# A per-expert bias moves from a VectorE addition on 128 partitions to a 3-row bf16 matmul in the same PSUM accumulation

## The diff under test

The biases of the 8 experts are no longer broadcast to 128 partitions as float32 (1 MB written by the DMA) but to 3 partitions. Between turns 2 and 3 of the second pass VectorE splits them, in two halves of 1024 values, into three bf16 parts held in the space of the weights w1, with w2r as scratch. The loop over the turns of that pass becomes two loops, 0 to 2 and 3 to 47. In the last stage each slot gets one more matmul, a 3x128 matrix of ones by the 3x256 parts of its expert's bias, into the same accumulation; VectorE's addition of the bias, with its read of the expert's number and its semaphore, goes, and the multiply-add reads PSUM directly.

```diff
+        fbd = w1[0:3].rearrange("p a h c -> p (a h c)").bitcast(BF16).rearrange("p (e c) -> p e c", e=NE)
...
+        fbd_f, fbd_t = late[0:3, 0:NE * C], w2r[0:3].rearrange("p h c -> p (h c)").bitcast(BF16)
...
-        bd_all = Gf[:, OB_SLOTS * C:(OB_SLOTS + NE) * C].rearrange("p (e c) -> p e c", c=C)
...
+            def split(line_step, parts, left, t):
+                for n in range(2):
+                    line_step(e.tensor_copy(t, left))
+                    line_step(e.scalar_tensor_tensor(left, t, minus[:, n:n + 1], left, ALU.mult, ALU.add))
+                for to, of in parts:
+                    line_step(e.tensor_copy(to, of))
...
             one_hots(0, 2, ITEMS_2, 0, 1)
-            with e.Fori(0, TILES - 1) as i:
+            with e.Fori(0, SPLIT_AT) as i:
+                turn2(i)
+            e.wait_ge(d_fbd, 16)
+            for n in range(2):
+                a = slice(n * (NE * C // 2), (n + 1) * (NE * C // 2))
+                split(step, [(fbd.rearrange("p e c -> p (e c)")[:, a], fbd_f[:, a])], fbd_f[:, a], fbd_t)
+            e.sem_inc(s_fbd, 1)
+            with e.Fori(SPLIT_AT, TILES - 1) as i:
                 turn2(i)
...
             def result(i, u, turn, round_):
-                ex = e.value_load(et[0:1, bass.ds(i, 1)], min_val=0, max_val=NE - 1)
                 PY.wait(e, "y", i)
-                VO.wait(e, "o", i, 2)
-                hold(e)
-                VY.done(e.tensor_tensor((m_s, m_t)[u % 2][:], (B6, FT)[u % 2][:, 0:C],
-                                        bd_all[:, bass.ds(ex, 1), :].rearrange("p a c -> p (a c)"), ALU.add), "yb")
-                VY.wait(e, "yb", i)
...
-                VO.done(e.scalar_tensor_tensor(o_sb[:, u % OB_SLOTS, :], (m_s, m_t)[u % 2][:],
+                VO.done(e.scalar_tensor_tensor(o_sb[:, u % OB_SLOTS, :], (B6, FT)[u % 2][:, 0:C],
                                                prob_s[:, bass.ds(i, 1)], RB[:, u, HID:HROW], ALU.mult, ALU.add), "o")
-            e.wait_ge(d_fbd, 16)
...
-            e.dma_start(bd_all.rearrange("p e c -> p (e c)"), w["fbd"].rearrange("e c -> (e c)").partition_broadcast(P)
-                        ).then_inc(d_fbd, 16)
+            e.dma_start(fbd_f, w["fbd"].rearrange("e c -> (e c)").partition_broadcast(3)).then_inc(d_fbd, 16)
...
             e.wait_ge(d_wd, X_IN + 16 * NE)
+            e.wait_ge(s_fbd, 1)
...
-                    ins = e.matmul(acc, (HT, HT2)[u % 2][:, j, :], wd[:, bass.ds(ex, 1), j, :].rearrange("p a c -> p (a c)"),
-                                   start=(j == 0), stop=(j == HJ - 1))
-                PY.done(ins, "y")
+                    e.matmul(acc, (HT, HT2)[u % 2][:, j, :], wd[:, bass.ds(ex, 1), j, :].rearrange("p a c -> p (a c)"),
+                             start=(j == 0), stop=False)
+                PY.done(e.matmul(acc, ones3[:], fbd[:, bass.ds(ex, 1), :].rearrange("p a c -> p (a c)"),
+                                 start=False, stop=True), "y")
```

More of the change, by code:

```diff
@@ L44 @@
 NO_ROW = 1 << 20
+SPLIT_AT = 3
 RB_SLOTS = 8
@@ L456, in build @@
         s_prob, PROB_BASE = s_tab, 1
-        s_perm = sem("s_perm")
+        s_perm, s_fbd = sem("s_perm"), sem("s_fbd")
         assert RING2 - RING == RB_SLOTS
@@ L471, in build @@
         VO = Line(sem, "v_out", ["o"], 2)
-        VY = Line(sem, "v_biased", ["yb"])
         AT = Line(sem, "a_tailT", ["e0"], 2)
```

## The program it belongs to

```python
H = jax.nn.gelu(xf @ W1 + b1, approximate=False)          # 6250 x 1024
probs = jax.nn.softmax((H @ Wg + bg) / TEMP, axis=-1)      # 8 experts
assign = jnp.argmax(probs, axis=-1)
for e in range(Wd.shape[0]):
    y = H @ Wd[e] + bd[e]                                  # Wd[e] 1024 x 256, bd[e] 256
    sel = (assign == e)[:, None]
    out = out + jnp.where(sel, probs[:, e:e + 1] * y, 0.0)
```

## The kernel as it stood

| | before |
|---|---|
| median of 3 runs | 2358.46 us (2355.1 to 2358.74) |
| the profiled execution, its own time | 2358.74 us |
| its span in the profile | 2356.9 us |
| PE busy | 1892.7 us, 80% |
| DVE busy | 1157.8 us, 49% |
| POOL busy | 1684.1 us, 71% |
| mean granted TensorE clock | 0.896 of full speed |

### Its profile

One profiled execution on the slowest core, in us unless ns is written; L12 is line 12 of the kernel. 1 busy time (PEld: TensorE's weight loads), 2 busy tenths in 40 slices (PEclk: granted clock), 3 DMA queues, 4 the chain that ended last, 5 costly groups with the idle time before them and its releaser, 6 DMA issues.

```text
span 2356.9 us, 54725 instructions
## 1 busy us (share of the span) xinstructions
PE 1892.7 (80%) x9485; PEld 1169.5 (50%) x9486; DVE 1157.8 (49%) x3262; ACT 545.3 (23%) x1242; POOL 1684.1 (71%) x1781
## 2 busy tenths in 40 slices
PE   3799999878788878875999999988876553569998
PEld 2356555544455555552554444444433221248887
DVE  8545544443477777774444444444432221263333
ACT  6434444333222222220222222211110000111111
POOL 6777777777777777766777777777777777427663
PEclk9999999999789898997999999999987665669999
DMA  7444444444444444444555555544444443276552
GB/s 216 140 129 132 133 129 131 129 126 125 132 140 143 137 138 137 140 121 134 160 159 155 160 162 153 153 147 154 145 134 131 123 122 111 87 242 203 181 176 84
DMA packets 168630, 339.04 MB, mean 144 GB/s; under 512 B 43138, under 2 KB 103012, under 8 KB 168130
## 3 DMA queue, kind: packets, MB, share of 16 engines
q0 software_dynamic: 86560, 245.35, 35.7%
q10 hardware_dynamic: 42912, 59.40, 7.4%
q1 hardware_dynamic: 38786, 31.12, 4.4%
HBM read 275.03 MB, written 58.75 MB: 142 GB/s over the span
## 4 chain that ended last, share of the span: by engine, by line
PE 35%; POOL 21%; issue 18%; DVE 14%; DVEq 6%; DMA 2%; ACT 1%; POOLq 1%; SPq 1%; ACTq 1%
POOL big L771 21%; PE bank L590 11%; PE bank L1855 8%; PE bank L1621 7%; DVEq L524 2%; PE bank L1843 2%; PE bank L1627 2%; PE bank L1651 1%; PE bank L1646 1%; PE bank L1779 1%; DVEq L517 1%; DVE m_s L1094 1%; DMA big<-hh_d,edges 1%; DVE bank L1088 1%; DVE res L1124 1%
## 5 line engine op out<-in xcount | busy, mean ns | idle before, releaser
L771 POOL DMA_INDIRECT big<-xh_d,edges x771 | 738.3, 958 | 240.0 <-issue 227.6
L771 POOL DMA_INDIRECT big<-hh_d,edges x771 | 731.1, 948 | 242.8 <-issue 226.0
L1621 PE MATMUL bank<-big,S 128*128 x1960 | 596.1, 429 | 216.3 <-SPq L642 161.6
L966 DVE SCALAR_TENSOR_TENSOR S<-edges,tv,bank 128x512 f16<-128x512 f32 x490 | 365.3, 747 | 547.7 <-issue 343.2
L1621 PEld LDWEIGHTS bank<-big,S 128*128 128x128 f16 x1960 | 205.2, 105 | 514.5 <-issue 385.6
L1619 PE MATMUL bank<-ones,S 128*128 128x1 f16 x980 | 166.2, 170 | 75.5 <-DVE S L966 42.7
L590 PE MATMUL bank<-turned,x1T 128*128 128x512 f32 x392 | 195.4, 621 | 0.0
L1619 PEld LDWEIGHTS bank<-ones,S 128*128 128x128 f16 x980 | 96.0, 98 | 89.4 <-issue 47.5
L1545 ACT ACTIVATE x1T<-bank 128x256 f32<-128x256 f32 x49 | 18.9, 385 | 508.9 <-PE bank L1627 494.8
L780 POOL DMA_INDIRECT res<-hx_d,node_g x56 | 54.5, 973 | 77.6 <-DVEq L1306 59.4
L590 PEld LDWEIGHTS bank<-turned,abuf 128*128 128x128 f32 x784 | 96.8, 195 | 24.2 <-issue 23.0
(11 more groups left out here) (240 smaller groups left out, 2844.5 us busy)
## 6 DMA issues: line engine op xcount, KB each, us to landing
hx_d<-mbuf ACTq DMA_DIRECT2D x49, 512.0 KB
big<-xh_d,edges POOLq DMA_INDIRECT x771
big<-hh_d,edges POOLq DMA_INDIRECT x771
st<-xh_d SPq DMA_DIRECT2D x768, 1.0 KB
ik<-hh_d SPq DMA_DIRECT2D x768, 1.0 KB
ik<-xh_d SPq DMA_DIRECT2D x640, 1.0 KB
st<-hh_d SPq DMA_DIRECT2D x640, 1.0 KB
big<-in_fwd_dram SPq DMA_DIRECT2D x8, 1024.0 KB, 11.9
```

The source lines that it names most:

```text
L771: e.indirect_dma_start(GS[layer][:, r, n % SC, :], None, table, bass.IndirectOffsetOnAxis(ap=srcx[:, n:n + 1], axis=0)).then_inc(d_g[r], 16)
L966: VI.done(e.scalar_tensor_tensor(S[:, walk.u, :, :], dst[:, bass.ds(c * SC, SC)].unsqueeze(2).to_broadcast([P, SC, P]), tv[:, bass.ds(k, 1 ...
L1621: ins = e.matmul(AGG[:], S[:, walk.u, j, :], GS[layer][:, bass.ds(slot, 1), j, :].rearrange("p a c -> p (a c)"), start=False, stop=False, ...
```

## Forecast, written ahead of the run

The prediction took the last stage to be bound by TensorE and summed 2358.5 + 23.5 (bias matmuls) - 0.6 (shorter end) = 2381.4 us, range 2373 to 2385, with the second pass's split and the smaller broadcast counted as nothing.

## On the chip

Slower: a run takes 0.97% more time than it did.

| | before | after |
|---|---|---|
| median | 2358.03 us, 4 runs (2355.10 to 2358.74) | 2381.86 us, 4 runs (2376.34 to 2383.80) |
| ratio | | 1.0097, 95% interval 1.0084 to 1.011 |
| span of the profiled execution | 2356.9 us | 2377.5 us |
| DVE busy | 1157.8 us | 1154.7 us |
| PE busy | 1892.7 us | 1899.3 us |

The kernel became about 1% slower. The two spans differ by 20.6 us, and nearly all of it lies in the last stage: GpSimd issues the first gather of that stage at 2097.86 us before and at 2097.73 us after.

A forecast was written before the change was run, and what follows sets the result against it.

The forecast's parts named there:

- The binding engine: Last stage: TensorE sets the pace, 4.33 us a slot, busy 60 of 60 us; VectorE's bias addition runs beside it.
- The price isn't the columns: Last stage: the new matmul costs 0.42 us a slot, as the bias in the first pass does, not its columns alone.
- 56 x 0.42 = 23.5 us: Last stage: cost added by the new bias matmul, once in each of 56 slots, at the first pass's 0.42 us.
- the price been taken from the columns alone: Last stage: if weights load under running matmuls, only the 256 columns remain, 0.108 us; total 2364 us.
- The rival that the prediction named: Last stage: columns fill hidden gaps, bias free; shorter end and missing 1 MB broadcast give 2356 us; faster 0.02, same 0.03.
- Why the load is exposed: First pass, carried to last stage: bias weights load only once the float32 stream is issued, after 0.33 us without a load.
- The shorter end: End of last stage: VectorE's addition and its hand-over behind the last product go, saving 0.6 us.
- The split absorbed in the second pass: Second pass: some 12 us of VectorE splitting counts 0, since GpSimd's gathers set the pace and their ring absorbs TensorE delays.

## Afterwards

### Why the prediction held, and which of its terms was too large

The prediction was 2381.4 us (2373 to 2385); the measured median is 2381.86 us. The main cause is the one it named: in the last stage, where TensorE is busy all the time, each of 56 slots got one more matmul, and it cost 0.36 us. With that matmul alone left out the kernel took 2356.98 us against 2356.18 us before (ratio 1.0004, 0.9995 to 1.0014).

**The binding engine: right.** The prediction read that TensorE goes from transposes to products and back without a gap, 4.33 us a slot, while VectorE's bias addition runs beside it. After the change a slot takes 4.69 us at the same granted clock of 1.00. VectorE's work between 2115 and 2340 us fell from 79.0 to 56.4 us, and beside a busy TensorE that bought nothing.

**The price isn't the columns: right, and a little too high.** The prediction took 0.42 us a slot from the first pass, where a 3-row bf16 bias matmul already stands between full-height (128-row) float32 ones. The last stage shows 0.36 us. So the step that was mis-sized is "56 x 0.42 = 23.5 us"; it is 56 x 0.36 = 20.2 us. The parts before the bias agree (0.10 and 0.09 us of gap, then 0.21 us each). They differ behind it: the first pass's transposes reach the next group 0.55 us after they start where 0.43 is their rate, 0.12 us exposed; the last stage's 8 transposes lose 0.06 us. What makes this last 0.06 us was not tried. Had the price been taken from the columns alone, 0.108 us, the sum would have been 2364 us, well under every measured run of the changed kernel (2376.34 us and up). The rival that the prediction named, columns that cost nothing and 2356 us, fails by the 0.36 us a slot.

**Why the load is exposed: seen in the rows, its cause left open.** The prediction said that the 3-row weights are loaded only when the float32 stream has been issued. The runs show what decides that. It is not the type: with the bias as one float32 row in the float32 stream the slot took 5.11 us, 0.35 us beyond its columns. It is not each such matmul: with the 3-row matmul issued twice in a row, the second added 0.11 us (4.80 us a slot). It is the step between full-height weights and weights of few rows, to and fro: with the bias padded to 128 rows of bf16 the slot was 4.44 us, only the columns, and the kernel took 2364.57 us; with two slots' 3-row matmuls side by side a pair cost 0.47 us in place of 0.72 us, and the kernel took 2371.63 us. What in TensorE makes this step dear is not shown.

| bias matmul in each slot | rows loaded | slot, us | over no bias matmul, us |
|---|---|---|---|
| none | | 4.33 | |
| padded, bf16 (and zeros, f16) | 128 rows | 4.44 | 0.11 |
| pairs of 3-row matmuls | 3 rows | 4.57 (9.13 / 2) | 0.24 |
| the change | 3 rows | 4.69 | 0.36 |
| the change's matmul issued twice | 3 rows | 4.80 | 0.47 |
| one float32 row | 1 row | 5.11 | 0.78, of it 0.43 for columns |

The Trainium skill, in "TensorE: Matmul & The Clock Gate" under "Step-by-step: what each phase is for", says that TensorE pulls weight loads ahead of running matmuls when the row groups don't conflict or the load goes to the background buffer. The traces agree for loads of one height: they begin up to 0.22 us ahead of their matmul. From 128 rows to 3 or 1 and back none was ahead, in the rows read here. Under "LDWEIGHTS (loading the stationary operand)" the same page says that a load of 32 rows takes as long as one of 128. The rows agree for 3 rows, 0.09 us against 0.10 us; but the duration of the load isn't its price, since one is hidden and the other not.

**The shorter end: right.** The prediction counted -0.6 us for the addition and hand-over behind the last product. With the bias matmul alone left out, VectorE's last operation ended 4.29 us after the start of the last products (2345.93 to 2350.22 us), against 4.99 us before (2344.20 to 2349.19): 0.7 us shorter. The last products and VectorE's last operation, without the matmul and then before:
```profile
2345.93 3.62 PE L1867 MATMUL bank<-big,mbuf 128*128 x16
2349.74 0.48 DVE L1353 SCALAR_TENSOR_TENSOR big<-bank,prob_s,res 128x256 f32<-128x256 f32 x1 [2.81 <-PE bank L1867]
...
2344.20 3.62 PE L1855 MATMUL bank<-big,mbuf 128*128 x16
2348.71 0.48 DVE L1340 SCALAR_TENSOR_TENSOR big<-m_t,prob_s,res 128x256 f32<-128x256 f32 x1 [0.18 <-DVE m_t L1333]
```

**The split absorbed in the second pass: right but for half a microsecond.** The prediction counted 0 for some 12 us of VectorE there. The split took 9.5 us (1142.38 to 1151.86), and after the first the gathers never waited over 0.3 us. From the first gather of the pass to the last it is 965.5 us against 965.0 before, and 965.7 us with the bias matmul left out.

**The stage's start, not in the sum.** In the profiled executions the first products took 4.51 us after and 3.46 us before, and the transposes ahead of them 1.97 and 1.61 us. In both TensorE had waited 6.9 us for gathered rows and then ran the first slot's transposes with the granted clock at 0.50, its lower level (1.2 GHz); the clock rose to the upper one (2.4 GHz) later after the change. The windows, before and then after:
```profile
2105.00:2110.00 5.00, 4.51 (x24) 4.12 (x24) 1.38 (x2) 0.60 (x1) 3.78 (x4) 0.84 0.70 190
...
2105.00:2110.00 5.00, 4.71 (x17) 4.18 (x18) 1.39 (x2) 0.60 (x1) 3.78 (x5) 0.57 0.67 181
```
The granted clock is 0.84 before and 0.57 after. With the bias matmul left out it was 0.56, and the same transposes and products took 1.97 and 4.11 us: so of this loss of 1.4 us at least 1.0 us does not come from the matmul. Whether the rest of the change causes it, or chance, is open: there is one trace of the kernel before.

**The sum as measured.** For the stage, 56 x 0.36 + 1.05 + 0.36 - 0.7 = 20.9 us, and from the second slot's transposes to VectorE's last operation it grew by 20.8 us (243.7 to 264.4 us); the second pass adds 0.5 us. With the bias matmul left out the same terms give 1.0 - 0.7 and 0.7 us for the second pass, 1.0 us in sum, in line with the medians (2356.98 against 2356.18). For the change the medians differ by 23.8 us (by the ratio's interval 19.8 to 25.9 us), 2 to 3 us more than these terms, which no trace explains; the profiled execution before was the slowest of its four (2358.74 us). So the hit to half a microsecond owes something to chance: the mechanism that the prediction gave sums to 20 us, and its term that was too large by 3.3 us stood in for the stage's start and for that rest.

### What to carry to other kernels

Before work goes to an engine that sets the pace, look in the trace for the same instruction between the same neighbours and take start-to-start distances, not the column count and not the record's duration: here they said 0.42 us where the columns said 0.11 and the run 0.36. A bias as a matmul of 3 rows inside a stream of 128-row matmuls cost about 0.25 us each beyond its columns here; pad it to full height with zeros (0.11 us in all) or put several side by side. Even then it must replace something on the path: an addition on an engine that has time to spare was free here but for 0.7 us at the very end, and the padded version was still slower than before, 1.0034 times.

### What the runs showed of the hardware beyond that

VectorE's split slowed GpSimd's gathers while it ran. Three of them in the changed kernel, then VectorE's casts between float32 and bf16 at that time:
```profile
1144.18 1.02 POOL L774 DMA_INDIRECT big<-hh_d,edges  x1 [0.30 <-issue]
1145.51 1.72 POOL L774 DMA_INDIRECT big<-hh_d,edges  x1 [0.30 <-issue]
1147.53 1.11 POOL L774 DMA_INDIRECT big<-hh_d,edges  x1 [0.30 <-issue]
...
1144.39 0.68 DVE L966 CAST w2r<-big 3x1024 bf16<-3x1024 f32 x1
...
1146.42 0.68 DVE L969 CAST w<-big 3x1024 bf16<-3x1024 f32 x1
1147.13 0.68 DVE L966 CAST w2r<-big 3x1024 bf16<-3x1024 f32 x1
```
An undisturbed gather takes 0.95 us. What counts is not that a cast falls into a gather but where. The first of these has a whole cast inside it and takes 1.02 us; the second was 0.91 us on its way, nearly done, when a cast began, and ended at 1147.23 us, 0.13 us after that cast; the third began while a cast ran and ended 0.83 us after it. The six gathers under the split keep to this: four end 0.12 to 0.13 us after a cast's end, the two that began during a cast 0.82 and 0.83 us after it. So a cast on only 3 partitions can add 0.77 us to a gather of 0.95 us. Together the six took 2.3 us more than six of 0.95 us, on the engine that sets that pass's pace; the whole pass is only 0.5 us longer from first gather to last, and where the rest went is not known. The Trainium skill, in "SBUF — State Buffer" under "SBUF: two separate sides", says that a VectorE operation in a 2-port mode holds a port pair that GpSimd needs to write the descriptors of its DMAs, until it ends. The trace fits with that: gathers caught by a cast end 0.12 to 0.13 us after it. No run took the casts away by themselves.

Whether the exposed load sets in below 128 rows or at some other height was not tried; the runs have 1, 3 and 128 rows.
